# Low terms cut into one subtraction per tile, and group transposes moved one step, in a six-layer graph network kernel

**Profile.** The page is one execution under the profiler, slowest core; times in us unless marked ns, Lnnn a source line. Parts: engine busy times, 40 slices in busy tenths (PEclk is TensorE's granted clock), DMA queues, the critical chain, the costliest instruction groups (busy, mean ns, idle before and its releaser), DMA issues.

```text
span 4797.5 us, 67657 instructions
## 1 busy us (share of the span) xinstructions
PE 4435.0 (92%) x18799; PEld 3238.3 (68%) x18799; DVE 3031.1 (63%) x6880; ACT 2665.6 (56%) x3373; POOL 3121.9 (65%) x3415
## 2 busy tenths in 40 slices
PE   4999999899988999899988999889998899999999
PEld 3666788587756777477764777567784856666665
DVE  7788766466664666566665666646565566666666
ACT  5667433565536665466545655366554255555555
POOL 5777764077762777457772777627774077877886
PEclk7999999999999999999998999999999899999999
DMA  6444653255533554255543555335545100000000
GB/s 224 155 157 139 209 155 91 79 167 166 155 98 122 171 167 145 58 189 167 158 125 104 165 166 152 98 123 171 165 144 179 39 10 9 9 8 9 8 8 8
DMA packets 197167, 560.26 MB, mean 117 GB/s; under 512 B 44306, under 2 KB 63228, under 8 KB 196668
## 3 DMA queue, kind: packets, MB, share of 16 engines
q0 software_dynamic: 109728, 299.78, 21.3%
q1 hardware_dynamic: 79676, 227.39, 13.9%
q10 hardware_dynamic: 7392, 28.90, 1.5%
HBM read 481.66 MB, written 74.24 MB: 116 GB/s over the span
## 4 chain that ended last, share of the span: by engine, by line
PE 66%; POOL 10%; issue 9%; DVE 6%; DMA 5%; ACT 3%; ACTq 0%; DVEq 0%; POOLq 0%; SPq 0%
PE bank L998 24%; PE bank L1172 11%; PE bank L1181 6%; PE bank L1074 6%; PE bank L903 5%; POOL BIG L737 5%; POOL G L737 5%; PE bank L900 4%; PE bank L946 3%; PE bank L1027 3%; DMA G<-y_table,idx 2%; DMA BIG<-y_table,idx 2%; ACT Gsp L1250 1%; DVE BIG L1506 1%; DVE onehot L1528 1%
## 5 line engine op out<-in xcount | busy, mean ns | idle before, releaser
L737 POOL DMA_INDIRECT G<-y_table,idx x1416 | 1450.1, 1024 | 989.1 <-DMA y_table<-BIG 504.2
L998 PE MATMUL bank<-Ac,Ych 128*128 128x512 f32 x7644 | 1829.9, 393 | 19.3 <-DVE Ych L1512 19.0
L998 PEld LDWEIGHTS bank<-Ac,Ych 128*128 128x128 f32 x7644 | 1447.4, 189 | 328.3 <-DVE Ych L1512 20.2
L1263 ACT CAST Ac<-BIG 128x2048 fp32r<-128x2048 uint8 (+1 forms) x546 | 912.9, 1687 | 373.1 <-PE bank L903 248.2
L737 POOL DMA_INDIRECT BIG<-y_table,idx x870 | 897.7, 1032 | 265.2 <-issue 251.8
L1528 DVE TENSOR_SCALAR onehot<-iota,rel 128x128 fp32r<-128x128 f32 x2290 | 541.5, 306 | 204.2 <-PE bank L903 175.6
L2007 DVE TENSOR_TENSOR G<-G,bank 128x448 f32<-128x448 f32 x784 | 462.1, 619 | 215.2 <-ACT G L1427 112.1
L903 PE MATMUL bank<-Gsp,onehot 128*128 128x512 f32 x1750 | 514.3, 415 | 20.9 <-DVE Gsp L1519 20.7
L1519 DVE TENSOR_TENSOR Gsp<-G,Gsp 128x1024 fp32r<-128x1024 f32 (+1 forms) x230 | 271.0, 1178 | 351.2 <-ACT Gsp L1250 350.9
L1642 DVE TENSOR_TENSOR Z<-Z,bank 128x512 f32 x546 | 374.1, 685 | 185.9 <-PE bank L998 139.3
L1432 ACT ACTIVATE G<-G,fsh,fsc 128x448 f32<-128x448 f32 x448 | 334.0, 757 | 250.9 <-DVE G L2007 245.5
(11 more groups left out here) (226 smaller groups left out, 5354.2 us busy)
## 6 DMA issues: line engine op xcount, KB each, us to landing
BIG<-adjacency SPq DMA_DIRECT2D x273, 448.0 KB, 3.5
BIG<-y_table SPq DMA_DIRECT2D x27, 896.0 KB, 6.5
G<-y_table,idx POOLq DMA_INDIRECT x1416, 2.9
y_table<-BIG SPq DMA_DIRECT2D x25, 896.0 KB, 3.8
adjacency<-BIG ACTq DMA_DIRECT2D x7, 3136.0 KB, 12.9
BIG<-y_table,idx POOLq DMA_INDIRECT x870
BIG<-in_x SPq DMA_DIRECT2D x14, 896.0 KB, 7.4
y_table<-BIG ACTq DMA_DIRECT2D x7, 896.0 KB, 3.7
```

The costliest lines, as they stand in the source:

```text
L737: nc.gpsimd.indirect_dma_start(out=rows[:, j, :], out_offset=None, in_=y_table, in_offset=bass.IndirectOffsetOnAxis(ap=idx[:, t:t + 1], ax ...
L998: last = mm(bank[2 * (k % 2) + b][:, 0:UW], Ych[pos % 2][:, i, s, b * P:(b + 1) * P], Ac[x_ % NAC][:, i - CA * h, :], start=(i == 0 and s ...
L1263: nc.scalar.copy(Ac[x_ % NAC][:, 0:t1 - t0, :], Land[k % NL][:, t0:t1, :]).then_inc(s_ac, 1)
```

**Timings so far.**

| | us |
|---|---|
| runs shown: median of 3 (lowest to highest) | 4800.57 (4792.5 to 4800.67) |
| profiled execution: its time, its span | 4799.28, 4797.5 |
| PE, DVE, ACT, POOL busy in the span | 4435.0, 3031.1, 2665.6, 3121.9 |
| layer 0 and what stands before it | 0 to 924 |
| layers 1 to 5, from the end of one W2 to the next | 924 to 3722 |
| the rest (mixing, experts) | 3722 to 4797 |

**Task.**

```python
xn = layernorm(x)                                # 6250 nodes x 256, 100000 edges sorted by dst
h = xn
for layer in range(6):
    agg = segment_sum(h[src], dst, n)
    z = (h + agg) @ W1[layer] + b1[layer]
    z = relu(batchnorm(z, g1[layer], be1[layer]))
    z = batchnorm(z @ W2[layer] + b2[layer], g2[layer], be2[layer])
    h = z if layer == 5 else relu(z)
x = x + h + mix(xn)                              # per-head linear attention
x = x + ffn(layernorm(x))                        # 8 experts, three products each, softmax weights
```

**Patch.** Three things. The low term of a quad is written by one subtraction per tile (128x256) in place of one of 128x1024; the low term of a chunk by seven in place of one of 128x1792; the semaphore goes up after the last piece. In layers 1 to 5 a group that ends at step e with e + 1 < 75 has its transposes at step e + 2 in place of e + 1, and its sum into Z at DVE's step e + 3 in place of e + 2. Groups that end later, and layer 0, keep their place.

```diff
+        def columns_step(e):
+            return e + 1 + (e + 1 < W1G)
+        def columns_at(l, n):
+            if first_layer(l):
+                return ends_group(n - 1)
+            for e in (n - 2, n - 1):
+                if ends_group(e) is not None and columns_step(e) == n:
+                    return ends_group(e)
+            return None
         def columns_done(l, g):
...
-            return s_mmq, quads_before(l) + GROUPS[g][1] + 2
+            return s_mmq, quads_before(l) + columns_step(GROUPS[g][1]) + 1
...
-                    if ends_group(n - 1) is not None:
-                        group_columns(l, ends_group(n - 1))
+                    if columns_at(l, n) is not None:
+                        group_columns(l, columns_at(l, n))
...
             def low_terms(l, pos):
                 dve.wait_ge(s_sh, l * NC + pos + 1)
-                tt(Ych[pos % 2][:, :, 1, :], Rb[row_buffer(pos)], Ych[pos % 2][:, :, 0, :].bitcast(fp32),
-                   ALU.subtract).then_inc(s_sl, 1)
+                for i in range(CT):
+                    last = tt(Ych[pos % 2][:, i, 1, :], Rb[row_buffer(pos)][:, i, :],
+                              Ych[pos % 2][:, i, 0, :].bitcast(fp32), ALU.subtract)
+                last.then_inc(s_sl, 1)
             def quad_low(l, n):
                 dve.wait_ge(s_gh, (l - 1) * N1 + n + 1)
-                m = tiles(n)
-                tt(Gsp[n % RQ][:, 0:m, 1, :], gathered(l, n)[0][:, 0:m, :], Gsp[n % RQ][:, 0:m, 0, :].bitcast(fp32),
-                   ALU.subtract).then_inc(s_gl, 1)
+                for j in range(tiles(n)):
+                    last = tt(Gsp[n % RQ][:, j, 1, :], gathered(l, n)[0][:, j, :],
+                              Gsp[n % RQ][:, j, 0, :].bitcast(fp32), ALU.subtract)
+                last.then_inc(s_gl, 1)
...
-                    if ends_group(n - 2) is not None:
-                        add_group(l, ends_group(n - 2), dense[0])
+                    if n > 0 and columns_at(l, n - 1) is not None:
+                        add_group(l, columns_at(l, n - 1), dense[0])
```

**Estimate beforehand.** The gather queue was taken to bound the kernel: -88 (shorter holds) + 15 (ring waits) + 2 (first chunk) = -71 us, from 4799.3 to 4728 us. The range, with PE's rival, was 4690 to 4775 us.

**After the run.** Run time went down by 1.5%.

| | before | after |
|---|---|---|
| median, us (lowest to highest, 4 runs each) | 4797.1 (4792.5 to 4800.67) | 4723.37 (4720.36 to 4726.5) |
| profiled execution, us | 4799.28 | 4720.36 |
| ratio, 95% interval | | 0.9847 [0.983, 0.9864] |

The two medians lie 73.7 us apart; the profiled pair shows more, since the execution profiled after is the fastest of its four.

What follows compares the result with a forecast made beforehand.

Steps and rivals of the forecast that it cites:

- The gather queue sets the pace: Layers 1 to 5: POOL's gathers, issue and ring waits, 472 us a layer, fill the whole stretch in which a layer gathers.
- Subtractions with two SBUF inputs hold gathers up: Layers 1 to 5: gathers wait for the end of DVE's low-term subtractions, 143 us in all, 28.6 a layer.
- A quarter of the hold is left: Layers 1 to 5: with pieces 11 us a layer of 28.6 stay held, so POOL saves 88 us in all.
- gathers in step with the quads: One bound on the hold left: 91 quads a layer each hold a gather for 0.10 us, 9 us a layer.
- gathers that start anywhere: Other bound on the hold left: 28% remains for quads, 16% for chunks, 7 us a layer.
- Ring waits +15: POOL in layers 1 to 5: 3 us a layer given back waiting for free ring buffers, 15 us.
- First chunk +1.9: Each layer's first chunk, on PE's path: its low term takes 0.38 us longer in pieces, 1.9 us over five layers.
- Moved transposes nothing: PE's 23 moved groups of a layer's 28: costed at nothing, since the pace of the gathers covers it.
- What would show it: Signs: mean gather below 0.99 us, none above about 1.3, 455 x 4 low terms of 0.42, gathering stretches 14 us shorter.
- Holds over the whole run (4855): Rival at DVE's low terms: pieces overlap, so gathers wait for the run's end; 4855 us, slower, chance 0.05.
- PE as the bound (4752): Rival in layers 1 to 5: PE becomes the bound, only 47 us are won, 4752 us; chance 0.20.
- No gain (4801): Rival: holds have another cause, or POOL's gain is lost to landing; only longer runs count, 4801 us, chance 0.05.

Runs made afterwards that it cites:

- one SBUF input: The change with the quads' low terms left out, four instructions with one SBUF input (the rows times 0) in their place; 4686.16 us, ratio 0.9772.
- high term from PSUM: The change with ACT copying the rounded quad into two idle PSUM banks and DVE subtracting from there in two pieces of 512 columns; 4696.01 us, ratio 0.9795.
- the two runs with the last piece moved: The change with each quad's fourth low-term piece put behind the next quad's one-hots, run twice; 4734.41 and 4733.14 us, ratios 0.9875 and 0.9872.
- both halves apart: The change with transposes back at e + 1 took 4726.89 us; the change with low terms in one instruction each took 4799.2 us.

**Why the prediction was right, point by point.**

- **The gather queue sets the pace.** Shown: 77 of 79 us were won while layers gather, and holding gathers up less (one SBUF input, high term from PSUM) goes on shortening the kernel, although PE has 80% of the page's chain. In the kernel from PSUM the queue no longer sets it alone: 58.5 us less of gathers gave 29 us.
- **Subtractions with two SBUF inputs hold gathers up.** Shown from both sides: with whole subtractions the mean gather is 1.03 us, in two pieces 0.989, and with the second side of the same two pieces read from PSUM 0.952. That two inputs are needed is not so: the one-input instructions held 182 of 310, for less. The Trainium skill's inference that `tensor_tensor` does not stall descriptor generation ("SBUF — State Buffer", section "Who interferes with whom") does not agree with these numbers where it is taken for gathers, and the measurement decides. Which part of a gather is held no run shows; the same section would let its reading of SBUF contend with two SBUF inputs.
- **A quarter of the hold is left.** 12.5 us a layer against 11, so holds gave back 143 - 62 = 81 us where 88 stood. The step that chose 11, gathers in step with the quads, is half right: of 438 gathers that start inside a quad's run, 178 start in the last piece and carry 26.5 of the run's 54.6 us. It counted 91 a layer in step, held for 0.10 us, which is 9 us; 36 a layer are, held for 0.15, which is 5.3. The other 260 carry 5.6 us a layer that the step left out. That 11 came so near is partly luck. And that this phase could be avoided is refuted by the two runs with the last piece moved: in another phase the pieces hold as much, 13.8 and 14.9. The bound "gathers that start anywhere", 7, was too low, because it took its 28% off holds that were low themselves. By the same rule, as an estimate with one start every 2358 / 1750 = 1.35 us, whole subtractions of the quads would have held gathers for 191 us; 104.5 were measured, since 185 of the 435 gathers that started in one did so in its last 0.13 us, where nothing is held.
- **Ring waits +15.** Measured 67.9 - 54.5 = 13.4. Issue, which the sum held fixed, fell by 4.8.
- **First chunk +1.9.** 21.0 - 19.0 = 2.0.
- **Moved transposes nothing.** Shown by both halves apart. Only with gathers faster than any in the forecast does it look different.
- **What would show it.** The mean is 0.982 us, below 0.99, and each gathering stretch about 15.5 us shorter (77.4 / 5), where 14 was said. Two slips: 455 x 4 low terms were to be seen; there are 1750, as the last quad of a section has two tiles. And the longest gather was to be 1.3 us; it is 2.175.
- **The rivals.** Holds over the whole run (4855): eight of 370 held gathers ran past an inner end, not all. PE as the bound (4752): PE followed, with 16 us a layer without work in place of 27, and the one-input kernel shows that more could be won. No gain (4801): out.

**What to carry to other kernels.**

A wait that a profile names is the last of a row: before moving work to avoid it, follow the row to its first link, and ask whether that link's pace changes. A page's chain through one engine is no proof either that its work is what bounds. When one engine's instructions are longer than their median in places, look for what ran on the other engines at those moments, and where the long ones end. If a subtraction on VectorE has to run beside gathers that GpSimd issues, read one side from PSUM, or else cut it up: here two pieces did what four and eight did. Here ScalarE had time for the copies (busy 67% of the span with them, 56% before), and two banks stood idle.

**What the runs showed of the hardware.**

- A held gather ends 0.81 to 0.84 us after the end of the piece or subtraction that held it, in the cases read, before and after.
- Six gathers of 1750 took over 1.5 us, past two or three inner ends, against what the prediction assumed of a piece's end. The longest, in layer 3:

```profile
2231.10 1.42 DVE L1534 TENSOR_TENSOR Gsp<-G,Gsp 128x256 fp32r<-128x256 f32 x4
2231.16 2.17 POOL L750 DMA_INDIRECT G<-y_table,idx  x1 [0.30 <-issue]
```

  It started 0.06 us into the run, ran past all three inner ends and finished 0.82 us behind the last. The five others, 1.62 to 1.63 us, are the same gather near the start of each layer, which begins some 0.05 us before the third piece does and is held to the end of the fourth. Why these don't get in at an inner end stays open.
- One-hots, which read SBUF on one side and write it, hold a little: in layers 1 to 5, 219 gathers started in them after the change and lost 2.4 us together. With one-input low terms it was 285 and 10.8 us.
- Sums that read one side from PSUM hold nothing: 297 gathers started in them after the change, in layers 1 to 5, and none took over 0.02 us more than the median. Nor does a statistics instruction with one input in SBUF (`BATCH_NORM_STATS2`, 56 starts). Which property of an instruction decides, the runs don't tell.
